# Another order of one batch's pieces in a pipelined attention and expert block: z's products first, the output projection in the third group, the router in the next iteration

## The edit

The product with z writes into a buffer of its own, `y_n`, and stands first on VectorE in an iteration. The fp32 output projection (`wo`) moves from the second group to the third, with the experts' first product (`up`) behind it; v0 to v2 move from the third to the second. The transpose of x2 and the router's product move from the fourth group of an iteration to the end of the first group of the next; the router's result shares the bank of the transpose. The other engines' lists follow. Loading wo gets its own semaphore and moves ahead of the loop. The core of the diff:

```diff
 SLOTS = [
-    [("q", HEAD), ("rowsum", SUM), ("k", HEAD), ("up", EXP)],
-    [("wo", OUT)],
+    [("q", HEAD), ("rowsum", SUM), ("k", HEAD), ("x2T", EXP), ("router", EXP)],
     [("v0", HEAD), ("v1", HEAD), ("v2", HEAD)],
-    [("x2T", OUT), ("v3", HEAD), ("down", EXP), ("router", OUT), ("xT", NORM)],
+    [("wo", OUT), ("up", EXP)],
+    [("v3", HEAD), ("down", EXP), ("xT", NORM)],
 ]
...
-SAME_BANK = {"router": "down"}
+SAME_BANK = {"router": "x2T"}
...
+        y_n = sb("y_n", [P, PAIRS, L])
...
+            sp.dma_start(wo_sb[:, :, :], wo.rearrange("(c p) d -> p c d", p=P)).then_inc(w_loaded["o"], 16)
...
                 if HEAD in it.parts:
                     high_part("k", 1)
                 if EXP in it.parts:
+                    reach(act, unit_done["x2T"], b - 2)
+                    reach(act, unit_done["up"], b - 3)
+                    nc.scalar.activation(x2T[:, :], ps("x2T")[:, 0:L], ACT.Copy).then_inc(x2T_copied, 1)
+                if it.attends:
+                    square(2)
+                if it.attends:
+                    square(3)
+                if SUM in it.parts:
+                    copy_y(3, 0, nxt)
+                if HEAD in it.parts:
+                    for i in range(3):
+                        copy_v(i)
+
+                if it.attends:
+                    square(4)
+                    square(5)
+                    copy_y(0, 1, par)
+                if EXP in it.parts:
                     reach(act, unit_done["up"], b - 2)
                     reach(act, unit_done["down"], b - 3)
...
-                    part = y_sb[par][:, 2 * g:2 * g + 2, :]
-                    dve.tensor_tensor(part, z_wide[:, 2 * g:2 * g + 2, :], part, ALU.mult).then_inc(y_normed[g], 1)
-
-                if it.attends:
-                    add_one(0)
-                if HEAD in it.parts:
-                    low_part("q", 0)
-                if it.attends:
-                    add_one(1)
+                    reach(dve, unit_done["wo"], b - 2)
+                    dve.tensor_tensor(y_n[:, 2 * g:2 * g + 2, :], z_wide[:, 2 * g:2 * g + 2, :],
+                                      y_sb[par][:, 2 * g:2 * g + 2, :], ALU.mult).then_inc(y_normed[g], 1)
+
                 if OUT in it.parts:
                     normalise(0)
                     normalise(1)
+                if it.attends:
+                    add_one(0)
...
                 if OUT in it.parts:
                     normalise(2)
                     normalise(3)
+                if it.attends:
+                    add_one(1)
...
                 def route():
-                    ps = ps_m[banks["router"]] if EXP in it.parts else take("router")
-                    reach(pe, x2T_copied, b - 1)
+                    ps = ps_m[banks["router"]]
+                    reach(pe, x2T_copied, b - 2)
                     pe.matmul(ps[0:1, L:L + E], x2T[:, 0:1], wr_sb[:, :], start=True, stop=True
                               ).then_inc(unit_done["router"], 1)
...
                 if isinstance(b, int) and b == 2:
-                    pe.wait_ge(rest_loaded, 16 * 7)
+                    pe.wait_ge(w_loaded["o"], 16)
+                if isinstance(b, int) and b == 3:
+                    pe.wait_ge(rest_loaded, 16 * 6)
```

More of the change, by code:

```diff
@@ L48 @@
 SLOTS = [
-    [("q", HEAD), ("rowsum", SUM), ("k", HEAD), ("up", EXP)],
-    [("wo", OUT)],
+    [("q", HEAD), ("rowsum", SUM), ("k", HEAD), ("x2T", EXP), ("router", EXP)],
     [("v0", HEAD), ("v1", HEAD), ("v2", HEAD)],
-    [("x2T", OUT), ("v3", HEAD), ("down", EXP), ("router", OUT), ("xT", NORM)],
+    [("wo", OUT), ("up", EXP)],
+    [("v3", HEAD), ("down", EXP), ("xT", NORM)],
 ]
 BANKS = 3
-WEIGHT_PAIRS = ("qk", "v")
-SAME_BANK = {"router": "down"}
+WEIGHT_GROUPS = ("qk", "v")
+SAME_BANK = {"router": "x2T"}
 Iteration = namedtuple("Iteration", "b parity attends parts first_bank before")
@@ L113, in pieces @@
 def pieces(parts):
-    wanted = [piece for slot in SLOTS for piece in slot if piece[1] in parts]
-    names = [name for name, _ in wanted]
-    return [(name, part) for name, part in wanted if SAME_BANK.get(name) not in names]
+    return [piece for slot in SLOTS for piece in slot if piece[1] in parts and piece[0] not in SAME_BANK]
 def banks_of(it):
@@ L206, in block_kernel @@
         w_absmax = sb("w_absmax", [P, 2, 2])
[L207 to L210, removed]
+        w_top = sb("w_top", [2, 3])
+        w_floor = sb("w_floor", [2, 3])
+        w_top2 = sb("w_top2", [2, 3])
+        w_diag = sb("w_diag", [2, 3, 2])
         w_pow2 = sb("w_pow2", [P, 2, 2])
@@ L260, in block_kernel @@
         ps_m = [ctx.enter_context(nc.psum_tensor(f"ps_m{i}", [P, 512], F32)) for i in range(BANKS)]
-        w_loaded = {c: sem(f"w_{c}_loaded") for c in ("q", "k", "v")}
+        w_loaded = {c: sem(f"w_{c}_loaded") for c in ("q", "k", "v", "o")}
         rest_loaded = sem("rest_loaded")
@@ L310, in block_kernel @@
         n_stack = 16 * 2
+        across = [ps_s[0][:, 0, :], ps_s[0][:, 1, :]]
+        wide = [ps_s[1][:, 0, :], ps_s[1][:, 1, :]]
         block = ctx.enter_context(nc.Block())
@@ L321, in _ @@
             sp.dma_start(x_in[1][:, :, :], x_v[1]).then_inc(x_loaded[1], 16)
+            sp.dma_start(wo_sb[:, :, :], wo.rearrange("(c p) d -> p c d", p=P)).then_inc(w_loaded["o"], 16)
             def load_rest():
-                sp.dma_start(wo_sb[:, :, :], wo.rearrange("(c p) d -> p c d", p=P)).then_inc(rest_loaded, 16)
                 sp.dma_start(wr_sb[:, :], wr).then_inc(rest_loaded, 16)
@@ L412, in _ @@
             pool.memset(ones_2[:, :], 1.0)
+            pool.memset(w_absmax[:, :, :], 1.0)
             pool.memset(minus_half[:, :], -0.5).then_inc(consts_done, 1)
@@ L430, in mask @@
                                        pattern=[[0, 2], [0, 2], [1, P]], channel_multiplier=-1).then_inc(masked[p], 1)
+                if it.attends:
+                    mask(0)
+                    mask(1)
                 if EXP in it.parts:
@@ L442, in run @@
                     last.then_inc(up_picked, 1)
-                if it.attends:
-                    mask(0)
-                if EXP in it.parts:
                     for k in range(TOP):
@@ L450, in run @@
                                        ALU.add).then_inc(b2_summed, 1)
-                if it.attends:
-                    mask(1)
-                if EXP in it.parts:
                     reach_apart(pool, b2_summed, b - 2, consts_done)
@@ L460, in run @@
                     mask(2)
+                    mask(3)
                 if NORM in it.parts:
@@ L463, in run @@
                 if it.attends:
-                    mask(3)
+                    mask(4)
+                    mask(5)
                 if OUT in it.parts:
@@ L467, in run @@
                 if it.attends:
-                    for p in range(4, PAIRS):
-                        mask(p)
+                    mask(6)
+                    mask(7)
             iterations(pool, B, run)
@@ L492, in copy_y @@
                     reach(act, pv_done[g], b + ahead)
-                    if g == 0:
-                        reach(act, unit_done["wo"], b + (ahead - 2))
+                    reach(act, y_normed[g], b + (ahead - 2))
                     nc.scalar.activation(y_sb[side][:, 2 * g:2 * g + 2, :], ps_y[:, :, :], ACT.Copy
@@ L505, in copy_v @@
                 def copy_v(i):
-                    if isinstance(b, int) and b == -1:
+                    if b == -1:
                         act.wait_ge(scales_done[1], 1)
@@ L514, in run @@
                 if isinstance(b, int) and b == 2:
-                    act.wait_ge(rest_loaded, 16 * 7)
+                    act.wait_ge(rest_loaded, 16 * 6)
                     b2_flat = b2_half[:, :, :].rearrange("p e d -> p (e d)")
@@ L559, in run @@
                     copy_y(1, 1, par)
[L560 to L563, removed]
                 if HEAD in it.parts:
@@ L576, in maxima @@
             def maxima(g):
-                for i, c in enumerate(WEIGHT_PAIRS[g]):
+                for i, c in enumerate(WEIGHT_GROUPS[g]):
                     dve.wait_ge(w_loaded[c], 16)
[L580 to L583, removed]
+                    src = wqkv[:, slice(*w_cols[c])]
+                    last = dve.tensor_reduce(w_absmax[:, g, i:i + 1], src, AX_X, ALU.max, apply_absolute_value=True)
                 last.then_inc(absmax_done, 1)
@@ L588, in scale_weights @@
                 dve.wait_ge(top_across, g + 1)
-                dve.tensor_reduce(w_top[:, g:g + 1], ps_s[0][0:2, g, 0:P], AX_X, ALU.max).then_inc(top_step, 1)
+                dve.tensor_reduce(w_top[:, g:g + 1], across[g][0:2, 0:P], AX_X, ALU.max).then_inc(top_step, 1)
                 dve.wait_ge(top_step, 4 * g + 1)
@@ L601, in finish_scales @@
                 dve.wait_ge(pow2_wide, g + 1)
-                dve.tensor_copy(w_pow2[:, g, :], ps_s[1][:, g, 0:2]).then_inc(scale_step, 1)
-                dve.wait_ge(scale_step, 3 * g + 1)
+                dve.tensor_copy(w_pow2[:, g, :], wide[g][:, 0:2]).then_inc(scale_step, 1)
```

(65 more changed lines are left out.)

## The program it belongs to

```python
x = x + attn(layernorm(x)); x = x + ffn(layernorm(x))

# attn: a second-order feature map; q^T k is squared, (t + 1)^2 + 1 up to a factor
A = tril(einsum('bhnf,bhmf->bhnm', qf, kf))
y = einsum('bhnm,bhme->bhne', A, v)
z = 1.0 / (row sums of A + 1e-12)
out = (y * z).reshape(b, l, 16 * 64) @ Wo

# ffn: the first token of a batch chooses 2 of 8 experts for the whole batch
scores0 = x[:, 0, :] @ Wr + br
_, idx = top_k(scores0, 2)
h = gelu(x @ W1[idx] + b1[idx]); o = mean over the two of (h @ W2[idx] + b2[idx])
```

## Baseline

| | value |
|---|---|
| time, median of 3 runs | 698.77 us (696.3 to 699.25) |
| the profiled execution's own time | 699.17 us |
| its span | 697.0 us |
| TensorE busy | 654.8 us (94%) |
| VectorE busy | 523.4 us (75%) |
| ScalarE busy | 460.4 us (66%) |
| GpSimd busy | 355.6 us (51%) |
| mean granted clock of TensorE | 0.977 |

### Profiler output for the unedited kernel

How to read it: one execution, slowest core, us unless ns; L and a number is a source line. 1 busy time by engine, 2 the same in 40 slices (tenths; PEclk the granted TensorE clock), 3 DMA queues, 4 the chain that set the end, 5 groups by cost and what they waited for, 6 DMA issues and landing times. The chain is left out here.

```text
span 697.0 us, 18121 instructions
## 1 busy us (share of the span) xinstructions
PE 654.8 (94%) x5958; PEld 436.0 (63%) x5958; DVE 523.4 (75%) x1279; ACT 460.4 (66%) x739; POOL 355.6 (51%) x651
## 2 busy tenths in 40 slices
PE   2889999999999999999999999999999999999854
PEld 1446666666666666766666666666666766665553
DVE  6576887778788877877887778788877878876621
ACT  1785777676667867766677676667776766677400
POOL 1343555555555555555555555555555555555521
PEclk9899999999999999999999999999999999999976
DMA  3476565666555656655565656555656655554330
GB/s 113 139 219 180 129 164 146 163 170 157 145 140 145 151 152 159 174 149 142 132 163 140 163 161 165 139 144 138 159 145 159 175 157 137 147 141 109 79 76 15
DMA packets 89388, 100.77 MB, mean 145 GB/s; under 512 B 16146, under 2 KB 76818, under 8 KB 85266
## 3 DMA queue, kind: packets, MB, share of 16 engines
q1 hardware_dynamic: 89362, 100.44, 55.4%
HBM read 78.39 MB, written 21.50 MB: 143 GB/s over the span
## 5 line engine op out<-in xcount | busy, mean ns | idle before, releaser
L429 POOL TENSOR_SCALAR_AFFINE_SELECT a_sb<-a_sb 128x512 f32<-128x512 f32 x256 | 186.9, 730 | 188.1 <-DVE a_sb L649 188.1
L487 ACT ACTIVATE a_sb<-ps_s,t_scale 128x768 f32<-128x768 f32 x256 | 223.9, 908 | 80.2 <-PE ps_s L822 79.1
L649 DVE TENSOR_SCALAR a_sb<-a_sb 128x768 f32<-128x768 f32 x256 | 163.4, 639 | 57.4 <-ACT a_sb L487 56.8
L839 PE MATMUL ps_y<-a_sb,v_sb 128*64 128x256 f32 (+1 forms) x2048 | 196.0, 334 | 0.0
L839 PEld LDWEIGHTS ps_y<-a_sb,v_sb 128*64 128x64 f32 x2048 | 127.7, 137 | 57.6 <-issue 21.0
L895 PE MATMUL ps_m<-wo_sb,y_sb 128*128 128x128 f32 x1024 | 123.6, 279 | 0.0
L895 PEld LDWEIGHTS ps_m<-wo_sb,y_sb 128*128 128x128 f32 x1024 | 117.9, 193 | 5.5 <-issue 5.3
L495 ACT ACTIVATE y_sb<-ps_y 128x512 f32<-128x512 f32 x128 | 77.9, 609 | 36.3 <-PE ps_y L839 36.3
L686 DVE TENSOR_TENSOR y_sb<-z_wide,y_sb 128x512 f32<-128x512 f32 x128 | 94.9, 781 | 0.0
L509 ACT ACTIVATE v_sb<-ps_m,v_scale 128x512 f32<-128x512 f32 x128 | 83.4, 711 | 8.3 <-PE ps_m L885 8.3
L655 DVE TENSOR_TENSOR a_sb<-a_sb 128x512 f32<-128x512 f32 x128 | 87.0, 679 | 0.5 <-POOL a_sb L429 0.5
(11 more groups left out here) (75 smaller groups left out, 781.1 us busy)
## 6 DMA issues: line engine op xcount, KB each, us to landing
z_wide<-inverse_sums SPq DMA_DIRECT2D x64, 512.0 KB, 6.6
qk_parts<-qk_parts_sb SPq DMA_DIRECT2D x64, 256.0 KB, 2.2
q_stack<-qk_parts SPq DMA_DIRECT2D x64, 256.0 KB, 3.0
k_stack<-qk_parts SPq DMA_DIRECT2D x64, 256.0 KB, 3.0
x_in<-in_L_attn_hidden_states SPq DMA_DIRECT2D x32, 128.0 KB, 7.2
x_res<-in_L_attn_hidden_states SPq DMA_DIRECT2D x32, 128.0 KB, 6.9
out<-y_out SPq DMA_DIRECT2D x32, 128.0 KB, 2.1
w_sb<-in_L_ffn_W SPq DMA_DIRECT2D x2, 512.0 KB
```

Of the source, the lines that this page charges most:

```text
L429: pool.affine_select(out=blocks, in_=blocks, compare_op=ALU.is_ge, fill=0.0, base=0, pattern=[[0, 2], [0, 2], [1, P]], channel_multiplier= ...
L487: nc.scalar.activation(a_sb[par][:, p, :, P:P + HC], ps_s[p % 2][:, :, 0:HC], ACT.Square, bias=1.0, scale=t_scale[:, 0:1]).then_inc(square ...
L649: dve.tensor_scalar(part, part, 1.0, None, ALU.add).then_inc(one_added[p], 1)
L839: last = pe.matmul(ps_y[i * DV:(i + 1) * DV, p % 2, 0:cols[1] - cols[0]], v_sb[side][:, t, h * DV:(h + 1) * DV], a_sb[side][:, p, i, cols[ ...
```

## A guess before measuring

The prediction took TensorE to bound the middle of the kernel. From 699 us it added 29 for the router's waits and 1 for VectorE, less 3 at the start: 726 us, 8 times in 10 between 708 and 737.

## Measured

Run time went up by 1.4%.

| | before | after |
|---|---|---|
| time, median of 4 runs | 697.77 us (696.3 to 699.25) | 707.3 us (706.46 to 708.88) |
| ratio, 95% interval | | 1.0139 (1.0108 to 1.0171) |
| span of the profiled execution | 697.0 us | 705.5 us |
| TensorE busy, granted clock | 654.8 us, 0.977 | 650.4 us, 0.988 |

What follows compares the result with a forecast made beforehand.

Steps and rivals of the forecast that it cites:

- TensorE bounds the middle, so a new order can gain only at the ends: Middle of the kernel: TensorE busy all 20.00 us of each full stretch, products unchanged, so reordering gains only in filling and draining.
- The router waits once per batch for the copy of x2T behind the evictions of the row sums and of k: Behind k's projection, each batch: transposes end near 420.3, ScalarE's copy at 421.1, router starts near 421.2; TensorE idles 0.9 us.
- That costs 32 x 0.9 = 29 us: Whole kernel: TensorE stands still 0.9 us at the router in each of 32 batches, adding 29 us.
- 1 us more for VectorE's later work: VectorE, near the row sums: k's low part about 1 us later, and the sum over keys; 1 us allowed in total.
- 3 us gained at the start, because the output projection no longer waits for all weights: Start: first output projection no longer waits for all expert weights, about 3 us gained where TensorE has 3 us free.
- The end was put at nothing: Drain: no term of its own in the sum; filling and draining together were put at 57 us before the change.

## Looking back

### Why the prediction had the sign but not the size

The forecast was 726 us, with 708 to 737 as its range. The kernel took 707.3 us after 697.8, a loss of 9.5 us where 27 were forecast.

The main cause of the loss is one wait of TensorE in each iteration. The router's product stands directly behind the transpose of x2 and reads ScalarE's copy of it; ScalarE evicts k first. The row of the router shows 0.74 us of idle TensorE ended by that copy, and an iteration grew from about 20.06 us to 20.75. With the copy put ahead of k's eviction, the wait fell to 0.47 us, the iteration to 20.40 and the time to 700.1 us.

Taking the wait away alone did not undo the loss. With the transpose moved ahead of the row sums the router waited no more, but the time was still 703.3 us, because a second limit of nearly the same length lies behind the wait. On VectorE the change puts the first norm ahead of x1, the sum of output projection and residual, so that x1 waits for GpSimd's first deviation. With that norm behind x1's moments as well, the iteration took 19.94 us and the kernel 685.4. With the norm moved alone and the wait left in, it took 708.6: the wait is enough by itself to make the kernel as slow as it was.

Point by point:

- *TensorE bounds the middle, so a new order can gain only at the ends.* Right for this change: from 200 to 600 us TensorE was busy for 399.6 of 400 us before and is for 384.5 after. As a rule it was not exact. With both limits taken away, the stretch between the third and the last row sums took 574.4 us, 4.7 less than before, as the same products took about 19.88 us an iteration and not 20.04. A better order did gain in the middle.
- *The router waits once per batch for the copy of x2T behind the evictions of the row sums and of k.* Right: the wait is there in all 32 batches, 22.9 us in total. The Trainium skill, page "TensorE: Matmul & The Clock Gate", Part 2, says that matmuls stay in program order and that only weight loads are pulled ahead; the trace agrees, as the scores that stand behind the router and do not depend on it start at 406.91, after the router at 406.78.
- *That costs 32 x 0.9 = 29 us.* This step failed. The stretch from the third to the last row sums became 19.0 us longer, so the term was 10 us too high. Three things make up the difference. First, the wait is 0.74 us and not 0.9, and less in the drain. It was worked out by laying the 0.60 us rows of ScalarE end to end, though they overlap: k's eviction starts at 405.86 and the copy behind it at 406.35, 0.49 later. That is 6 us over 32 batches. Second, 1.5 us of the waits lie behind the last row sums, in a stretch that became shorter as a whole. Third, TensorE's own busy time in the middle fell by 2.4 us, which no term had; what made it fall was not run.
- *1 us more for VectorE's later work.* No such cost is seen: from 200 to 600 us the router's wait is 14.1 of TensorE's 15.5 us of idle time, and no wait for VectorE is listed there. But VectorE's new order was not free either. It was hidden. When the router's wait alone was removed, 0.67 to 1.1 us of waiting for xT's low part came up in its place, and the kernel took 703.3 us and not the 687 expected.
- *3 us gained at the start, because the output projection no longer waits for all weights.* The sign was right and the reason was not. In the profiled runs the start is 5.2 us shorter. No wait of the output projection for its load is seen in the kernel before. What the load held up was the store of k's parts, which the issuing engine awaited for 4.3 us in the kernel before and for 1.0 in the changed one. With the load alone put back in the changed kernel, that wait was 4.0 us and the time 711.8 us, 4.5 more. Part of the 5.2 is scatter. The third row sums start between 73.2 and 75.4 us in five kernels with the early load; with the late load they start at 76.5, 75.8 and 78.4, and the last two of these have the same program up to there. The Trainium skill, page "DMA: Bandwidth & Descriptors", section "Queues, rings and completion order", says that each DMA engine consumes descriptors in ring order; the store, awaited for 3 us longer with the load put back, agrees with it, though no run here separates that from bandwidth shared with the load.
- *The end was put at nothing.* This step failed as well: the end is 5.4 us shorter. Of that 3 us are shown: the kernel before, with the output projection put ahead of the experts' first product in the last iteration but one and nothing else, took 694.7 us after 697.7. The other 2.4 us were only read from the traces. From the last eviction of row sums to the last x1 the kernel before takes 23.5 us, the one with that single move 20.9 and the changed one 19.2; from there to the end they take 16.0, 15.7 and 14.9. What made each part shorter beyond the 3 us was not run by itself.

By the measured terms the sum is 19.0 - 5.2 - 5.4 = 8.4, beside 8.5 us between the spans and 9.5 us between the medians. The forecast had 29 + 1 - 3 = 27. The middle, VectorE, the start and the end all erred to the same side, so no error hid another.

### What to carry to other kernels

On a saturated in-order engine, a piece that reads another engine's result needs independent pieces between its producer and itself, which together last at least as long as the other engine's queue ahead of that result. Here the row sums (1.9 us) and k's projection between the two were enough. Size such a wait by the spacing of starts on the other engine, not by the sum of row lengths. When a wait is removed, look for the limit just behind it: here two limits lay side by side, full iterations of 20.75 and of 20.70 us; removing the first brought 4 us and removing both 22. A pipeline's fill and drain deserve a line of their own in the sum, as each was worth 3 to 5 us.

### What the runs showed of the hardware

The same 32 products of the output projection took 3.84 us in the middle of the kernel, and in the drain 4.62 us in the kernel before, 6.15 in the changed one and 6.24 with that projection moved forward. The granted clock tells why. Busy time by stretch around the 6.24 us:

```profile
669.00:676.00 7.00, 6.64 (x35) 6.62 (x36) 2.38 (x5) 0.00 (x0) 3.34 (x8) 0.61 0.07 21
```

The clock was 0.61 of full speed on average, between the levels of 1.2 and 2.4 GHz, after a wait of 1.76 us and other idle time before it. In the kernel before, the projection came behind products that ran slowly themselves (2.05 us for the experts' first product, 1.03 elsewhere), and the clock was higher over the projection:

```profile
674.00:676.00 2.00, 1.52 (x4) 1.29 (x5) 0.00 (x0) 0.00 (x0) 1.92 (x6) 0.50 0.04 8
676.00:681.00 5.00, 4.94 (x34) 4.66 (x32) 0.02 (x1) 0.84 (x2) 0.01 (x1) 0.78 0.00 0
```

So in this drain, filling the idle time with a long group of products moved the slow stretch into that group, and paid back 3 us of the 4.2 that had been idle.
